# Between two layers of a two-layer token model: loads, squares, weight split, slot placement and slot tables rearranged

## The diff under test

The bias of the projection becomes a 128-row operand, of which 127 rows are zero; the three small products of a tile's placement become one of 65 rows (32 tile totals and the offsets, split in two bfloat16 rows) and the one with `upper_b`. The layer-1 constants are loaded after the sums of layer 0's rows, the attention's weights after the last output product, and the experts' gate weights where they were. Squares are taken and summed by quarters. `chosen` lies in another place of the memory, so that the split of the attention's weights can go to ScalarE and GpSimd ahead of the placement. The table of the slot tiles is built after the first sequence of the attention, and `edge` after the eighth. Slots are handed to GpSimd by quarters.

```diff
@@ SyncE
+            sp.wait_ge(x0_in, 16 * (UNITS0 * E0 + 1))
+            sp.wait_ge(acc_final, NT)
+            for dst, src in ((rT, router), (rrow, router_row), (jcol[:, :], jcols), (sel_f, sel_w), (iota[:, :], iotas)):
+                sp.dma_start(dst, src).then_inc(consts_loaded, 16)
+            sp.wait_ge(y_ready, NG)
+            sp.wait_ge(zeroed, 16 * (SLOTS // 1024))
+            for dst, src in ((aw[:, :, :], attn_w.rearrange("p (k n) -> p k n", k=4)),
...
+                sp.dma_start(dst, src).then_inc(attn_loaded, 16)
             sp.wait_ge(x1_ready, NG)
             sp.wait_ge(var_ready, 5)
-            for dst, src in ((rT, router), (rrow, router_row), (sg_w[:, :], shared_gate),
...
-                sp.dma_start(dst, src).then_inc(attn_loaded, 16)
             sp.dma_start(gate1[:, :], w_gate).then_inc(gate_loaded, 16)
@@ GpSimd
-            pool.wait_ge(slots_ready, 1)
+            w_qk = aw[:, 0:2, :].rearrange("p k n -> p (k n)")
+            pool.wait_ge(wq_scaled, 3)
+            nc.gpsimd.tensor_tensor(w_low[:, :], w_qk, w_qk_high[0].bitcast(F32), ALU.subtract).then_inc(w_split, 1)
             pool.wait_ge(zeroed, 16 * (SLOTS // 1024))
             for n in range(NT):
+                pool.wait_ge(slots_ready, n // 8 + 1)
@@ ScalarE
-                if g == 5:
-                    square(1, squares, 0)
-            for c in range(1, 4):
+                if g in (4, 6):
+                    square(1, squares, g // 2 - 2)
+            nc.scalar.activation(ln_std[:, 0:1], eps_col[:, :], ACT.Sqrt)
+            for c in range(2, 4):
                 square(1, squares, c)
             deviation(1)
-            act.wait_ge(attn_loaded, 16 * 10)
-            nc.scalar.mul(acols[:, 0, :], acols[:, 0, :], HD ** -0.5).then_inc(wq_scaled, 1)
-            nc.scalar.mul(aw[:, 0, :], aw[:, 0, :], HD ** -0.5).then_inc(wq_scaled, 1)
...
+            act.wait_ge(attn_loaded, 16 * 5)
+            nc.scalar.mul(acols[:, 0, :], acols[:, 0, :], HD ** -0.5).then_inc(wq_scaled, 1)
+            nc.scalar.mul(aw[:, 0, :], aw[:, 0, :], HD ** -0.5).then_inc(wq_scaled, 1)
+            act.wait_ge(wq_scaled, 2)
+            nc.scalar.copy(w_qk_high[0], aw[:, 0:2, :].rearrange("p k n -> p (k n)")).then_inc(wq_scaled, 1)
+            nc.scalar.activation(ln_std[:, 0:1], eps_col[:, :], ACT.Exp)
+            act.wait_ge(place_mm, 12)
@@ TensorE
-                    last = nc.tensor.matmul(rnn, ones[0:1, :], rows_sb[0:1, 256:384], start=False, stop=True)
+                    last = nc.tensor.matmul(rnn, ones, proj_bias, start=False, stop=True)
...
-                nc.tensor.matmul(dst, ones[0:1, :], offs[0:1, :], start=True, stop=False)
-                if n:
-                    nc.tensor.matmul(dst, upper_b[0:NT, n - 1:n].to_broadcast([NT, P]), tile_tot,
-                                     start=False, stop=False)
+                nc.tensor.matmul(dst, tiles_ahead[:, n:n + 1].to_broadcast([65, P]), tile_tot, start=True, stop=False)
                 nc.tensor.matmul(dst, upper_b, chosen[:, n, :], start=False, stop=True).then_inc(place_mm, 1)
@@ VectorE, between the layers
                     centre(1, g // 2 - 1)
-            dve.wait_ge(sil_ready, NG // 2)
-            dve.wait_ge(x1_ready, NG)
-            centre(1, 3)
-            variance(1, squares)
-            dve.wait_ge(attn_loaded, 16 * 10)
+                    if g >= 5:
+                        variance(g // 2 - 2)
+            dve.wait_ge(consts_loaded, 16 * 12)
             chain(V.tensor_copy(upper_b, upper))
...
             last.then_inc(bias_split, 1)
+            dve.wait_ge(bias_split, 1)
+            chain(V.memset(tile_tot, 0.0))
+            chain(V.memset(tiles_ahead, 0.0))
+            chain(V.tensor_copy(tiles_ahead[0:NT, 1:NT], upper_b[0:NT, 0:NT - 1]))
+            for k in (32, 64):
+                chain(V.memset(tiles_ahead[k:k + 1, :], 1.0))
+            dve.wait_ge(sil_ready, NG // 2)
+            dve.wait_ge(x1_ready, NG)
+            centre(1, 3)
+            variance(2)
+            variance(3)
             scale_rows(1)
...
-            V.tensor_copy(offs2[:, :, 1], first_odd).then_inc(offs_ready, 1)
+            chain(V.tensor_copy(offs2[:, :, 1], first_odd))
+            chain(V.tensor_copy(bias_b, offs[0:65, :]))
+            V.tensor_copy(tile_tot[32:33, :], bias_b[32:33, :])
+            V.tensor_tensor(tile_tot[64:65, :], offs[64:65, :], bias_b[64:65, :], ALU.subtract).then_inc(offs_ready, 1)
...
-            chain(places_of(NT - 1))
-            V.tensor_scalar(slot[:, :, :], place8[:, :, :], -1.0, None, ALU.add).then_inc(slots_ready, 1)
-            w_qk = aw[:, 0:2, :].rearrange("p k n -> p (k n)")
-            dve.wait_ge(wq_scaled, 2)
-            chain(V.tensor_copy(w_qk_high[0], w_qk))
-            V.tensor_tensor(w_low[:, :], w_qk, w_qk_high[0].bitcast(F32), ALU.subtract).then_inc(w_split, 1)
-            for c in range(4):
-                chain(V.tensor_scalar(junk[:, c % 2, 0:E1 // 2], cnt_inc, jcol[:, c:c + 1], None, ALU.is_le))
...
@@ VectorE, first half of the attention
                 attend(b0, x, True)
                 if x == 0:
-                    edges()
+                    tile_table()
                 with dve.Fori(b0 + 1, b0 + HB) as b:
                     attend(b, x, False)
+                if x == 0:
+                    edges()
```

More of the change, by code:

```diff
@@ L91, in build @@
         ginw = sb("ginw", [P, 4 * 128])
-        halfw = sb("halfw", [P, 6 * 128])
+        halfw = sb("halfw", [P, 7 * 128])
+        proj_bias = halfw[:, 768:896]
         whr, whz, whn, aT, cwT, projT = (halfw[:, 128 * k:128 * k + 128] for k in range(6))
@@ L152, in build @@
         att = sb("att", [P, NT, P])
-        chosen = att[:, :, :].rearrange("p n d -> p (n d)")[:, 0:NT * E1 // 2].bitcast(BF16) \
-            .rearrange("p (n e) -> p n e", e=E1)
         att_flat = att[:, :, :].rearrange("p n d -> p (n d)")
@@ L188, in build @@
         bf = small[:, 8 * E1 + 4 * P:].bitcast(BF16)
-        upper_b, ones_b, sel_b, tile_tot = bf[:, 0:P], bf[:, P:2 * P], bf[:, 2 * P:2 * P + 63], bf[0:NT, 320:320 + E1]
+        upper_b, ones_b, sel_b = bf[:, 0:P], bf[:, P:2 * P], bf[:, 2 * P:2 * P + 63]
+        tile_tot, tiles_ahead = bf[0:65, 320:320 + E1], bf[0:65, 320 + E1:320 + E1 + NT]
+        chosen = under("chosen", 0, [P, NT, E1], BF16)
         attn_stack = ExitStack()
@@ L386, in _ @@
                              slots0_y[:, :, :]).then_inc(y0_stored, 16)
+            sp.wait_ge(x0_in, 16 * (UNITS0 * E0 + 1))
[5 more added lines that the diff above has]
+            for dst, src in ((aw[:, :, :], attn_w.rearrange("p (k n) -> p k n", k=4)),
+                             (acols[:, :, :], attn_cols.rearrange("p (k n) -> p k n", k=2)),
+                             (sg_w[:, :], shared_gate), (sd_w[:, :], shared_down),
+                             (arows[:, :], attn_rows.partition_broadcast(P))):
+                sp.dma_start(dst, src).then_inc(attn_loaded, 16)
             sp.wait_ge(x1_ready, NG)
             sp.wait_ge(var_ready, 5)
-            sp.wait_ge(x0_in, 16 * (UNITS0 * E0 + 1))
-            for dst, src in ((rT, router), (rrow, router_row), (sg_w[:, :], shared_gate),
[L392 to L395, removed]
-                sp.dma_start(dst, src).then_inc(attn_loaded, 16)
             sp.dma_start(gate1[:, :], w_gate).then_inc(gate_loaded, 16)
@@ L947, in _ @@
                 turn(g, 1)
-            pe.wait_ge(attn_loaded, 16 * 10)
+            pe.wait_ge(consts_loaded, 16 * 12)
             pe.wait_ge(bias_split, 1)
@@ L1247, in centre, with variance @@
                     .then_inc(centred, 1)
-            def variance(layer, scratch):
-                for c in range(4):
[L1251 to L1256, removed]
+            def variance(c):
+                s = slice(8 * c, 8 * c + 8)
+                dve.wait_ge(squared, 4 + c + 1)
+                red = V.tensor_reduce(ln_sq[:, s],
+                                      squares[:, 1024 * c:1024 * c + 1024].rearrange("p (n d) -> p n d", d=P),
+                                      AX_X, ALU.add)
+                if c == 3:
+                    red.then_inc(var_ready, 1)
             def scale_rows(layer):
@@ L1280, in gin_biases @@
                 dve.wait_ge(consts_loaded, 16 * 7)
-                chain(V.tensor_scalar(halfw[:, :], halfw[:, :], 0.5, None, ALU.mult))
+                chain(V.tensor_scalar(halfw[:, 0:768], halfw[:, 0:768], 0.5, None, ALU.mult))
                 chain(V.tensor_tensor(gin_bias[:, 0:2], cols_sb[:, 0:2], cols_sb[:, 3:5], ALU.add))
@@ L1482, in _ @@
             dve.wait_ge(counts_mm, 2)
-            V.tensor_copy(tile_tot, ps_up[1][0:NT, 0:E1]).then_inc(tot_ready, 1)
+            V.tensor_copy(tile_tot[0:NT, :], ps_up[1][0:NT, 0:E1]).then_inc(tot_ready, 1)
             offs2 = offs.rearrange("p (k a) -> p k a", a=2)
@@ L1493, in places_of, with slots_of @@
                 return V.max(place8[:, n, :], place[:, n, :])
+            def slots_of(c):
```

(41 more changed lines are left out.)

## The computation

```python
x = L0_attn_x                                    # 16 x 256 tokens of 128
xn = layernorm(x)
s = recurrence(xn)      # an SSM and a GRU over 256 steps; output gate_0*(h_ssm@Cw.T+Cb+dx) + gate_1*(h_rnn@proj_w.T+proj_b)
g = silu(moe_top2_of_8(xn))
x = x + s * g
xn = layernorm(x)                                # here the change acts
s = attention(xn)                                # 16 heads of 64, one sequence of 256 at a time
probs = sigmoid(xn @ router_w.T + expert_bias)   # 160 experts, the best 8 of each token
g = silu(routed(xn, probs) + shared(xn))
return x + s * g
```

## Baseline

| | |
|---|---|
| median of 3 runs | 2097.85 us (2097.32 to 2103.74) |
| the profiled execution | 2108.92 us, span 2107.1 us |
| mean granted TensorE clock of it | 0.938 |
| PE busy | 1861.5 us (88%) |
| DVE busy | 1261.0 us (60%) |
| ACT busy | 885.4 us (42%) |
| POOL busy | 715.2 us (34%) |
| HBM traffic | 149.34 MB, mean 71 GB/s |

### Its profile

One profiled execution on the slowest core, in us unless ns is written; L12 is line 12 of the kernel. 1 busy time (PEld: TensorE's weight loads), 2 busy tenths in 40 slices (PEclk: granted clock), 3 DMA queues, 4 the chain that ended last, 5 costly groups with the idle time before them and its releaser, 6 DMA issues.

```text
span 2107.1 us, 49684 instructions
## 1 busy us (share of the span) xinstructions
PE 1861.5 (88%) x14389; PEld 1630.2 (77%) x14390; DVE 1261.0 (60%) x4522; ACT 885.4 (42%) x2903; POOL 715.2 (34%) x774
## 2 busy tenths in 40 slices
PE   4599999999999996679989898999996888888888
PEld 2266899999997775558888887899995777777777
DVE  4433444444445545657777777766663666666667
ACT  2211344444442223315555554555553444444444
POOL 0144100000007864026555655300004555455552
PEclk9787999999999998759999999999998999999999
DMA  9610011111101100301111111266661111111110
GB/s 348 265 35 31 24 35 39 36 35 35 38 27 29 31 23 17 141 15 44 65 41 63 42 64 41 91 200 197 196 198 54 36 41 39 34 40 40 40 40 25
DMA packets 154508, 149.34 MB, mean 71 GB/s; under 512 B 17043, under 2 KB 134486, under 8 KB 154198
## 3 DMA queue, kind: packets, MB, share of 16 engines
q1 hardware_dynamic: 131828, 100.99, 14.8%
q0 software_dynamic: 21760, 46.18, 7.4%
q10 hardware_dynamic: 866, 1.52, 0.2%
HBM read 70.95 MB, written 77.66 MB: 71 GB/s over the span
## 4 chain that ended last, share of the span: by engine, by line
PE 60%; DVE 13%; issue 11%; ACT 7%; another core or an unknown queue 6%; DVEq 1%; DMA 1%; ACTq 1%; SPq 0%; POOL 0%; POOLq 0%
PE ps_y L833 7%; PE ps_y L891 4%; PE ps_up L882 4%; ACT probs L720 4%; PE ps_up L1117 4%; PE ps_t L1134 3%; PE ps_t L1040 3%; PE ps_up L1016 3%; PE ps_rec L846 3%; PE ps_rec L848 3%; PE ps_t L851 3%; PE ps_t L849 3%; DVE negmax L1614 2%; PE ps_y L1029 2%
## 5 line engine op out<-in xcount | busy, mean ns | idle before, releaser
L720 ACT ACTIVATE probs<-ps_up,negmax 128x256 f32<-128x256 f32 x512 | 242.1, 489 | 424.2 <-DVE negmax L1614 301.2
L548 POOL DMA_INDIRECT rows_g<-ys_dram,slot x256 | 248.3, 970 | 476.2 <-DMA ys_dram<-slots_y 242.5
L536 POOL DMA_INDIRECT xs_dram<-xn_tok,slot x256 | 250.4, 978 | 268.3 <-DVE slot L1502 96.1
L1040 PE MATMUL ps_t<-v_sb,probsT 128*128 128x64 f32 x2048 | 273.0, 277 | 13.0 <-DVE ctx_sb L1597 8.0
L1040 PEld LDWEIGHTS ps_t<-v_sb,probsT 128*128 128x128 f32 x2048 | 253.8, 195 | 27.0 <-issue 19.2
L1614 DVE TENSOR_REDUCE negmax<-ps_up 128x2 f32<-128x512 f32 x256 | 164.9, 686 | 142.1 <-remote 79.3
L1029 PE MATMUL ps_y<-misc,probs 128*128 128x128 f32 x1024 | 172.6, 293 | 72.4 <-ACT probs L720 71.6
L833 PE MATMUL ps_y<-zeros 128*128 128x512 bf16 x752 | 229.9, 397 | 0.0
L1380 DVE SCALAR_TENSOR_TENSOR mixn<-ps_rec,cols_sb,th_r 128x16 f32<-128x16 f32 x256 | 59.8, 233 | 268.6 <-PE ps_rec L848 119.0
L1029 PEld LDWEIGHTS ps_y<-misc,probs 128*128 128x128 f32 x1024 | 113.6, 145 | 110.4 <-ACT probs L720 91.5
L1016 PE MATMUL ps_up<-kT,qT 64*128 64x256 f32 x1536 | 136.9, 315 | 33.2 <-DVE kT L1570 19.4
(11 more groups left out here) (245 smaller groups left out, 4493.5 us busy)
## 6 DMA issues: line engine op xcount, KB each, us to landing
xs_dram<-zeros SPq DMA_DIRECT2D x52, 512.0 KB, 5.4
xn_tok<-xs_dram SPq DMA_DIRECT2D x88, 256.0 KB, 2.8
ys_dram<-slots_y SPq DMA_DIRECT2D x84, 256.0 KB, 2.4
slots_x<-xs_dram SPq DMA_DIRECT2D x41, 128.0 KB, 2.1
ys_dram<-slots_y SPq DMA_DIRECT2D x40, 128.0 KB, 1.8
gate<-w_gate SPq DMA_DIRECT2D x1, 5120.0 KB, 19.3
down<-w_down SPq DMA_DIRECT2D x8, 640.0 KB
w_sb<-w POOLq DMA_DIRECT2D x16, 256.0 KB, 4.8
```

The lines of the kernel that those rows point to most:

```text
L536: nc.gpsimd.indirect_dma_start(xs_dram, bass.IndirectOffsetOnAxis(ap=slot[:, n, k:k + 1], axis=0), xn_tok[:, n, :], None).then_inc(scatter ...
L548: nc.gpsimd.indirect_dma_start(rows_g[:, i % 16, :], None, ys_dram, bass.IndirectOffsetOnAxis(ap=slot[:, i // TOPK1, i % TOPK1:i % TOPK1 + ...
L720: nc.scalar.activation(probs[:, a, i, :], ps_s[a][:, T * i:T * i + T], ACT.Exp, bias=negmax[:, a, i:i + 1], accum_out=sums[:, j % 4, i, a: ...
L1040: last = nc.tensor.matmul(ps_ctx[:, P * i + HD * a:P * i + HD * a + HD], probsT[:, a, kc, P * i:P * i + P], v_sb[:, j % 2, kc, HD * a:HD * ...
```

## Forecast, written ahead of the run

Between the layers every step was taken to stand on the path, so cuts there come off the end. Terms of 16, 11, 6 and 5 us sum to 38 us: 2060 us, between 2047 and 2076 us in 8 of 10 cases.

## Timing with the edit

Faster: a run takes 2.1% less time than it did.

| | before | after |
|---|---|---|
| median of 8 runs each | 2099.34 us (2097.09 to 2110.06) | 2055.16 us (2053.01 to 2059.76) |
| ratio | | 0.9787, 95% interval 0.9769 to 0.9806 |
| span of the profiled execution | 2107.1 us | 2054.8 us |
| mean granted TensorE clock | 0.938 | 0.953 |
| PE busy | 1861.5 us | 1816.0 us |

What follows compares the result with a forecast made beforehand.

Steps and rivals of the forecast that it cites:

- the placement loop: Placement, TensorE busy at clock 0.50: two bfloat16 products per tile take off 17 us, less 1 for preparing offsets: 16 us.
- VectorE would then set the pace: Placement loop: two bfloat16 products per tile should take less than VectorE's work, so VectorE, which idled 18.9 us, paces it.
- The loads: Tail behind the output products: earlier loads end VectorE's 12.3 us wait, fewer sums of squares, against casts and fills: 11 us.
- half of the sums of squares: Tail behind the output products: two of the four sums of squares, half of 4.52 us, leave it.
- the casts and fills: VectorE work now running before the last quarter is centred: a cost of about 4 us.
- The output products: TensorE limits this stage; a full-height bias product replaces the one-row product of 321 ns per pass: 6 us saved.
- the saving per tile: Output products: a full-height product should save 0.2 to 0.3 us in each of 32 tiles.
- What VectorE and ScalarE gave back: Output products: squares and sums now in the loop return some of the saving, leaving 6 us.
- Split and table: Ahead of the attention: weight split leaves VectorE, slot table moves into the attention's first sequences; together 5 us.
- the table: About 5 us of TensorE's 9.60 us idle ahead of the attention; only moves into it, 2 us counted as gained.
- The split alone: Splitting the attention's weights leaves VectorE: 3.5 us, including the 2.30 us subtraction.
- The clock as rival: Low clock moves into the attention for 60 us or more, giving back 40 us or over: near 2104 us; slower 0.03.

## Looking back

### Why the prediction came true, and which of its terms were off

The forecast was 2060 us, in a range of 2047 to 2076; measured were 2055.16 us, 44 us less than before instead of 38. The sum had four terms, and beside it stood one rival, a slower kernel by way of the clock. "The stretch" is the time from the first output product of layer 0 to the first product of the attention: 150.9 us in the kernel before, 101.3 us in the changed one.

**The main cause.** The largest term was the placement loop, in which TensorE did three small products for each of 32 tiles at a granted clock of 0.50 while VectorE waited. It was forecast at 16 us net. The loop went from 35.9 to 17.4 us while the preparation of the offsets grew by 0.8, so 17.7 us by the two traces; with the three products put back alone, the stretch grew by 19.7 us. The forecast that VectorE would then set the pace held: it waits 2.4 us for TensorE in the whole loop, where it had waited 18.9. The cause within the loop is the float32 product of one row. With three products of which the first was a bfloat16 product of 65 rows instead, only 3.9 of the 19.7 us remained. How much of this product's price is the float32 and how much the single row was not measured apart. An estimate: at the high clock a float32 product of 128 rows and 128 columns follows the next after 0.22 us in the changed kernel's output products, so one of 160 columns would take about 0.28 us, and the one-row product took 0.47 us.

How much of that is the clock can be read in the kernel before itself. The one-row product in its chain of waits, early and late in the same loop (start us, length us):

```profile
891.00 0.47 PE ps_rec L974 x2
891.71 0.46 PE ps_rec L974 x2
...
898.23 0.83 PE ps_rec L974 x2
899.43 0.83 PE ps_rec L974 x2
```

A tile took 0.71 us before the granted clock fell from 1.00 to 0.50 (2.4 to 1.2 GHz) at 892.6 us and 1.21 us after it. At the high clock 32 tiles would take about 23 us, an estimate from the 0.71 us. The new loop runs at 0.50 as well, at 0.46 us per tile over most of it and 0.54 on average (17.4 over 32), and can lose no more by it than VectorE's waits of 2.4 us. So by this estimate some 10 to 13 of the 18.5 us that the loop became shorter are there only because the clock was low.

**The loads.** Forecast 11 us: the wait of 12.3 us and half of the sums of squares, less the casts and fills. The tail from the last output product to the scaling of the rows went from 28.3 to 16.4 us, 11.9 less. With the loads alone late again, VectorE waited 12.3 us for them once more and the stretch grew by 12.7. The wait for the loads was right in cause and size. Two smaller steps of this term were wrong, in opposite directions. Only one of the four sums of squares left the tail and not two: the second stands behind the last output product, at 816.13 us. And the casts and fills were no new cost of 4 us: they took 3.0 us on the path of the kernel before as well, behind the loads (849.75 to 852.74 us), and take 3.8 us now (817.18 to 820.99). So the size of the whole term came out in part by luck.

**The output products: the term that was mis-sized.** Forecast 6 us, because VectorE and ScalarE, with squares and sums in their share, would give some of it back. The stage went from 41.0 to 28.9 us, 12.1 less; with the one-row product put back alone the stage grew by those 12.1 us and the stretch by 11.1. The step that was mis-sized is the saving per tile, 0.38 us (12.1 over 32) and not 0.2 to 0.3: the one-row product also delays the full one behind it, whose passes take 326 ns beside it and 275 without it. Weight loads (PEld) and products (PE) around one one-row product (L942) of the kernel before show the delay:

```profile
784.22 0.30 PEld L941 LDWEIGHTS ps_t<-halfw,hist_g 128*128 128x128 f32 x2
784.33 0.39 PE L941 MATMUL ps_t<-halfw,hist_g 128*128 128x128 f32 x2
784.64 0.29 PEld L942 LDWEIGHTS ps_t<-rows_sb,misc 1*128 1x128 f32 x2
784.64 0.48 PE L942 MATMUL ps_t<-rows_sb,misc 1*128 1x128 f32 x2
785.05 0.30 PEld L939 LDWEIGHTS ps_up<-misc,xnT 128*128 128x128 f32 x2
785.05 0.49 PE L939 MATMUL ps_up<-misc,xnT 128*128 128x128 f32 x2
```

The full product behind a full one (L941) has its weights loading 0.11 us ahead of it. The one-row product and the full one behind it start together with their loads. What VectorE and ScalarE gave back was about as small as the forecast let it be: in the 28.9 us of the stage VectorE was busy for 18.4, and the tail behind it took 16.4 us, against 14.9 with the one-row product, and so the slower stage, put back.

**Split and table.** Forecast 5 us. The gap between placement and attention fell from 9.9 to 1.9 us, but the table came back in full between the first and the second sequence of the attention: 3.6 us, where 3 of 5 had been expected. With the table alone put back ahead of the attention the stretch was 4.2 us longer. 8.0 less 3.6 is 4.4 us, near the forecast, though the table, counted at 2 us, brings none of it by the traces; that the total fits is luck. The split alone is worth 3.2 us on the stretch, and nothing that the measured time resolves.

**The clock as rival.** The slower end was to come from a low clock that moves into the attention. It did not: the first sequence took 54.7 us instead of 57.8, at a mean granted clock of 0.93 instead of 0.86, and gave 3.1 us that the forecast did not have. The price set on the rival was loose, too: a low clock that lasts 60 us costs at most 30 us against the high one, and a loss of 40 needs 80. In the kernel before the low clock lasted until 950.6 us, 16 us into the attention, and in the changed one until about 891 us, 8 us into it.

By the two traces the four terms come to 17.7, 11.9, 12.1 and 4.4 us, together 46 us where 38 were forecast, and the two profiled executions differ by 52 us, while the medians differ by 44. The 8 us between the last two are within what executions of the kernel before vary (2097.09 to 2110.06 us); in which stage they lie is not shown. So the median lies nearer to the forecast than the traces do.

### What to carry to other kernels

Look in a loop of small products for a float32 product of a single row: here one took 0.83 of 1.21 us per tile, and in the output products a float32 bias of 128 rows, 127 of them zero, was cheaper than one of one row. Before small work is moved off the gap between two stages, check whether the engine that does it is on the path in the next stage too; the table of 3.6 us cost the same in both places. Constants that wait for nothing should be loaded early and under a wait of their own: here ten loads, 2 MB of weights among them, issued late and under one shared wait cost 12.3 us.

### What the runs showed of the hardware

- A float32 product with one row of weights costs more than one with 128: in the output products a tile of four products took 0.90 us (28.9 over 32) with all four full and 1.28 us (41.0 over 32) with one of them a single row. In the rows above, the loads of the one-row product and of the full one behind it do not run ahead of their products, and in the old placement the unit that loads weights stood idle for 0.38 us before the 128-row load of a tile at the low clock (11.3 us in 32 tiles). The Trainium skill, "TensorE: Matmul & The Clock Gate", section "Step-by-step: what each phase is for", says that a weight load is pulled ahead of running products when the row groups don't conflict or when it goes to the background weight buffer. The traces show loads that ran ahead and loads that did not; which condition was missing for these, no run here shows.
- A short operation of VectorE waited for GpSimd to the end of a long one: 2.06 us for 80 elements, ending at 860.47 us, just behind GpSimd's subtraction that ended at 860.40; without it, 0.20 us. The Trainium skill, "SBUF — State Buffer", section "SBUF: two separate sides", calls the port pair that the two engines share "an exclusive lock, not a bandwidth split". The trace agrees: the operation ended when GpSimd's did. Which of two starts first decides who waits: VectorE's centring of 128x1024 took 1.22 us where it started 0.02 us ahead of GpSimd's addition, which then took 2.34 us (with the one-row product put back), and 2.24 us where it started 0.10 us behind an operation of GpSimd, which took 1.26 (the changed kernel).
- The granted clock fell to 0.50 at 892.6 us of the kernel before while TensorE was busy without a break in the placement (35.87 of 35.90 us), and it stayed there to the end of the loop. Ahead of the loop TensorE had been idle for 28.3 us, then busy for 21.6 of 27.0 us at a mean clock of 0.88, then for 7.4 of 8.8 us at 0.68. With the three products put back into the changed kernel it was the same on another chip: 37.88 of 37.90 us busy, at a clock of 0.51. So here a full busy share did not go with a high clock.
